# A selective-scan layer: ten instead of eight of a batch's products with C on GpSimd, and a new order of all five instruction streams

**Trace summary.** How to read it: one execution, slowest core, us unless ns; L and a number is a source line. 1 busy time by engine, 2 the same in 40 slices (tenths; PEclk the granted TensorE clock), 3 DMA queues, 4 the chain that set the end, 5 groups by cost and what they waited for, 6 DMA issues and landing times. The chain is left out here.

```text
span 700.1 us, 10548 instructions
## 1 busy us (share of the span) xinstructions
PE 593.3 (85%) x3486; PEld 459.6 (66%) x3486; DVE 614.2 (88%) x1122; ACT 564.2 (81%) x822; POOL 567.5 (81%) x385
## 2 busy tenths in 40 slices
PE   7278766889998989889998989899997987799895
PEld 4155654567766876667766876677765875677684
DVE  2879998899999999989998999999998999995532
ACT  2487685889998999979998999899998899883521
POOL 1199987869989999879989799889988899964353
PEclk9659997899999999999999999999999999999998
DMA  8641642055021801065012802075003820010000
GB/s 244 258 170 75 249 191 75 4 209 228 1 76 65 337 40 76 4 223 229 7 69 80 342 34 75 5 298 214 1 4 122 338 68 0 1 31 1 15 1 16
DMA packets 28422, 78.41 MB, mean 112 GB/s; under 512 B 4144, under 2 KB 19664, under 8 KB 20176
## 3 DMA queue, kind: packets, MB, share of 16 engines
q1 hardware_dynamic: 28368, 77.74, 30.0%
HBM read 75.11 MB, written 2.62 MB: 111 GB/s over the span
## 5 line engine op out<-in xcount | busy, mean ns | idle before, releaser
L366 POOL TENSOR_TENSOR hb<-u,b_all 128x1024 f32<-128x1024 f32 x128 | 301.8, 2373 | 3.2 <-PE y_ps L1071 2.5
L756 DVE TENSOR_TENSOR_SCAN s_ps<-s_ps,hb 128x512 f32<-128x512 f32 x192 | 230.8, 1217 | 8.3 <-POOL hb L366 5.2
L442 ACT ACT_TABLE_LOAD x149 | 191.2, 1283 | 3.4 <-PEq L1286 0.8
L528 ACT ACTIVATE s_ps<-dt,a_neg 128x512 f32<-128x512 f32 x256 | 168.9, 684 | 20.9 <-DVE hb L765 17.0
L1071 PE MATMUL y_ps<-ident,hb 128*128 128x128 f32 x1024 | 153.9, 284 | 13.0 <-POOL hb L375 7.7
L1071 PEld LDWEIGHTS y_ps<-ident,hb 128*128 128x128 f32 x1024 | 124.8, 147 | 41.2 <-issue 12.1
L384 POOL TENSOR_TENSOR act<-act,w_feat 128x512 f32<-128x512 f32 x88 | 113.0, 1285 | 45.1 <-DVE act L851 44.9
L765 DVE TENSOR_TENSOR hb<-s_ps,c_all 128x512 f32<-128x512 f32 x192 | 129.9, 678 | 1.4
L595 ACT ACTIVATE silu_g<-g_ps 128x512 f32<-128x512 f32 (+1 forms) x112 | 66.9, 598 | 41.5 <-PE g_ps L1123 40.6
L851 DVE TENSOR_TENSOR act<-silu_g,u_ps 128x512 f32<-128x512 f32 (+1 forms) x112 | 75.7, 676 | 25.5 <-PE u_ps L1123 24.4
L1170 PE MATMUL f_ps<-w_down,act 128*128 128x128 f32 x704 | 93.9, 278 | 1.1 <-POOL act L384 1.1
(11 more groups left out here) (135 smaller groups left out, 890.1 us busy)
## 6 DMA issues: line engine op xcount, KB each, us to landing
c_all<-bc_dram SPq DMA_DIRECT2D x32, 1024.0 KB, 5.0
b_all<-bc_dram SPq DMA_DIRECT2D x32, 1024.0 KB, 7.5
xln<-in_L_attn_x_dram SPq DMA_DIRECT2D x8, 256.0 KB, 2.8
x<-in_L_attn_x_dram SPq DMA_DIRECT2D x8, 256.0 KB, 2.9
out_dram<-y_out SPq DMA_DIRECT2D x8, 256.0 KB, 5.5
c_all<-in_L_ffn_wg_dram SPq DMA_DIRECT2D x1, 704.0 KB, 6.0
c_all<-in_L_ffn_wu_dram SPq DMA_DIRECT2D x1, 704.0 KB, 6.2
w_down<-in_L_ffn_wd_dram SPq DMA_DIRECT2D x1, 704.0 KB, 5.2
```

The lines of the kernel that those rows point to most:

```text
L366: G.tensor_tensor(hb[:, n % SLOTS:n % SLOTS + 2], u[:, h].unsqueeze(1).broadcast_to([P, 2, L]), b_all[:, s:s + 2], ALU.mult).then_inc(bu_r ...
L442: A.preload_act_table_set(name)
L528: A.activation(s_ps[:, n % BANKS], dt[:, h], ACT.Exp, scale=a_neg[:, h, s:s + 1]).then_inc(dA_ready, 1)
L756: V.tensor_tensor_scan(h_of, s_ps[:, n % BANKS], hb[:, n % SLOTS], 0.0, ALU.mult, ALU.add).then_inc(scan_done, 1)
```

**Starting point.**

| | before |
|---|---|
| median of 3 runs | 701.51 us (699.31 to 702.26) |
| profiled execution | 701.95 us, span 700.1 us |
| VectorE (DVE) busy | 614.2 us, 88% |
| TensorE (PE) busy | 593.3 us, 85% |
| GpSimd (POOL) busy | 567.5 us, 81% |
| ScalarE (ACT) busy | 564.2 us, 81% |
| mean granted TensorE clock | 0.951 |

**Task.**

```python
x = x + layernorm(mamba(layernorm(x)))          # x: 8 batches of 512 tokens x 128
x = x + layernorm(moe(layernorm(x)))
# mamba, for each of 256 channels and 16 states, over 512 tokens:
    xz = x @ W_in; xi, z = split(xz); xc = silu(conv4(xi) + conv_b)
    dt_r, Bp, Cp = split(xc @ W_x); dt = softplus(dt_r @ W_dt + b_dt)
    h = exp(dt * A) * h + dt * B * xc           # step by step along the tokens
    y = sum over states of h * C
    out = ((y + xc * D) * silu(z)) @ W_out
# moe: 8 experts of 176, top 2, and shared experts of 352 together
    out = sum_e w_e * (silu(x @ wg_e) * (x @ wu_e)) @ wd_e + (silu(x @ swg) * (x @ swu)) @ swd
```

**Change tried.** The states whose product with C is on GpSimd were each fourth one (1, 5, 9, 13 of 16, in both halves); now they are 1, 5, 7, 9 and 13, ten units of 32. The function on_pool also decides where the scan writes and what frees a PSUM bank. The lists of all five engines are put in another order; SyncE's, one iteration ahead of where it was, now has the store of a batch before the store of B and C and before the next load of c's first group. The work in all is the same. The diff, without most of the lists of ScalarE and TensorE:

```diff
@@ -39,6 +39,7 @@
     UNITS = NH * NS
     BANKS = 3
     SLOTS = 12
+    POOL_STATES = (1, 5, 7, 9, 13)
     QE = P // NE
     SHARED = [min(P, FS - P * j) for j in range((FS + P - 1) // P)]
     NSH = len(SHARED)
@@ -199,17 +200,17 @@
             return 0 <= b < NB
 
         def on_pool(k):
-            return k % 4 == 1
+            return k % NS in POOL_STATES
 
         def pool_units(n):
 
-            return (n + 2) // 4
+            return len(POOL_STATES) * (n // NS) + sum(s < n % NS for s in POOL_STATES)
 
         def vec_units(n):
             return n - pool_units(n)
 
         def run(iteration):
-            for i in range(-2, NB + 3):
+            for i in range(-3, NB + 3):
                 iteration(i)
 
         block = ctx.enter_context(nc.Block())
@@ -291,19 +292,19 @@
                 sp.dma_start(tokens(out[b]), y_out[:]).then_inc(y_stored, 16)
 
             def iteration(i):
-                ahead, nxt, cur, old, older, oldest = i + 2, i + 1, i, i - 1, i - 2, i - 3
-                load_c(cur, 1)
-                load_b(cur, 1)
-                load_b(cur, 2)
-                load_c(cur, 2)
-                load_b(cur, 3)
-                load_x(ahead)
-                load_c(cur, 3)
-                store_bc(nxt)
+                far, ahead, nxt, cur, old, older, oldest = i + 3, i + 2, i + 1, i, i - 1, i - 2, i - 3
                 load_c(nxt, 0)
-                store_y(oldest)
                 load_xres(cur)
                 load_b(nxt, 0)
+                load_b(nxt, 1)
+                load_b(nxt, 2)
+                load_c(nxt, 1)
+                load_c(nxt, 2)
+                load_b(nxt, 3)
+                load_x(far)
+                load_c(nxt, 3)
+                store_y(older)
+                store_bc(ahead)
 
             run(iteration)
             sp.wait_ge(y_stored, 16 * NB)
@@ -384,12 +385,12 @@
                 G.tensor_tensor(act[:, n % AR], act[:, n % AR], w_feat[:], ALU.mult).then_inc(actw_ready, 1)
 
             def iteration(i):
-                ahead, nxt, cur, old, older, oldest = i + 2, i + 1, i, i - 1, i - 2, i - 3
+                far, ahead, nxt, cur, old, older, oldest = i + 3, i + 2, i + 1, i, i - 1, i - 2, i - 3
                 bu(cur, 2)
                 weigh(older, 6)
-                bu(cur, 3)
                 times_c(cur, 1)
                 weigh(older, 7)
+                bu(cur, 3)
                 bu(cur, 4)
                 times_c(cur, 5)
                 bu(cur, 5)
@@ -397,20 +398,21 @@
                 add_relu(cur, 1)
                 scales_o(old)
                 weigh(older, 9)
+                times_c(cur, 7)
+                weigh(older, 10)
                 bu(cur, 6)
-                weigh(older, 10)
                 scales_x1(old)
+                make_u(cur, 1)
+                bu(cur, 7)
+                weigh(older, 11)
                 times_c(cur, 9)
-                make_u(cur, 1)
-                weigh(older, 11)
-                bu(cur, 7)
                 bu(cur, 8)
+                times_c(cur, 13)
                 weigh(older, 12)
+                bu(cur, 9)
                 weigh(older, 13)
-                bu(cur, 9)
-                times_c(cur, 13)
+                scales_x(ahead)
                 bu(cur, 10)
-                scales_x(ahead)
                 times_c(cur, 17)
                 scales_f(older)
                 bu(cur, 11)
@@ -420,10 +422,11 @@
                 bu(cur, 14)
                 bu(cur, 15)
                 add_relu(nxt, 0)
+                times_c(cur, 23)
                 weigh(old, 3)
+                make_u(nxt, 0)
+                weigh(old, 4)
                 times_c(cur, 25)
-                weigh(old, 4)
-                make_u(nxt, 0)
                 bu(nxt, 0)
                 weigh(old, 5)
                 times_c(cur, 29)
@@ -601,7 +604,10 @@
                 normalize(f_ps, f_ps, rsG, nmG, fn_ready)
 
             def iteration(i):
-                ahead, nxt, cur, old, older, oldest = i + 2, i + 1, i, i - 1, i - 2, i - 3
+                far, ahead, nxt, cur, old, older, oldest = i + 3, i + 2, i + 1, i, i - 1, i - 2, i - 3
+                discount(old, 29)
+                discount(old, 30)
+                discount(old, 31)
                 silu_tile(older, 6)
                 silu_z(cur, 0)
                 discount(cur, 0)
...
@@ -883,64 +886,62 @@
                 scan(cur, 7)
                 stats_o(old)
                 times_up(older, 9)
-                times_c(cur, 7)
                 scan(cur, 8)
+                times_c(cur, 8)
                 times_up(older, 10)
-                times_c(cur, 8)
                 add_x(old)
                 stats_x1(old)
+                times_up(older, 11)
                 scan(cur, 9)
-                times_up(older, 11)
                 scan(cur, 10)
                 scan(cur, 11)
                 times_c(cur, 10)
                 scan(cur, 12)
                 times_c(cur, 11)
+                times_up(older, 12)
                 stats_x(ahead)
                 times_c(cur, 12)
                 scan(cur, 13)
-                times_up(older, 12)
                 scan(cur, 14)
                 scan(cur, 15)
                 times_c(cur, 14)
-                times_up(older, 13)
                 scan(cur, 16)
                 times_c(cur, 15)
+                times_up(older, 13)
                 split_tokens(old)
                 times_c(cur, 16)
                 scan(cur, 17)
                 scan(cur, 18)
+                times_c(cur, 18)
+                scan(cur, 19)
+                router_max(old)
                 stats_f(older)
-                times_c(cur, 18)
-                router_max(old)
-                scan(cur, 19)
                 gate_y(cur, 0)
                 times_up(old, 0)
                 router_weights(old)
                 times_c(cur, 19)
                 scan(cur, 20)
+                times_c(cur, 20)
+                scan(cur, 21)
                 times_up(old, 1)
-                scan(cur, 21)
-                times_c(cur, 20)
                 scan(cur, 22)
+                times_c(cur, 22)
                 add_x1(older)
-                times_c(cur, 22)
+                times_up(old, 2)
                 scan(cur, 23)
-                times_up(old, 2)
-                times_c(cur, 23)
+                make_dt(nxt, 0)
                 scan(cur, 24)
-                make_dt(nxt, 0)
                 times_up(old, 3)
+                times_c(cur, 24)
                 scan(cur, 25)
-                times_c(cur, 24)
                 times_up(old, 4)
                 scan(cur, 26)
                 scan(cur, 27)
                 times_c(cur, 26)
                 scan(cur, 28)
                 times_c(cur, 27)
+                times_c(cur, 28)
                 times_up(old, 5)
-                times_c(cur, 28)
                 scan(cur, 29)
                 scan(cur, 30)
                 times_c(cur, 30)
@@ -977,7 +978,7 @@
 
             def misc_free(name, b):
                 i, at = b - misc[name][0], uses.index(name)
-                earlier = [(n, j + misc[n][0]) for j in range(-3, i) for n in uses]
+                earlier = [(n, j + misc[n][0]) for j in range(-4, i) for n in uses]
                 earlier += [(n, i + misc[n][0]) for n in uses[:at]]
                 earlier = [(n, before) for n, before in earlier if live(before)]
                 if earlier:
@@ -1175,97 +1176,97 @@
             busy(WARM)
 
             def iteration(i):
-                ahead, nxt, cur, old, older, oldest = i + 2, i + 1, i, i - 1, i - 2, i - 3
+                far, ahead, nxt, cur, old, older, oldest = i + 3, i + 2, i + 1, i, i - 1, i - 2, i - 3
                 gate_tile(older, 7)
+                sum_unit(old, 30)
+                down(older, 5)
+                sum_unit(old, 31)
                 sum_unit(old, 29)
-                sum_unit(old, 30)
-                sum_unit(old, 31)
+                up_tile(older, 7)
                 project_z(cur, 1)
-                up_tile(older, 7)
-                start_y(cur, 0)
                 project_dt(cur, 1)
                 gate_tile(older, 8)
+                start_y(cur, 0)
                 down(older, 6)
-                sum_unit(cur, 1)
                 up_tile(older, 8)
                 sum_unit(cur, 0)
-                down(older, 7)
+                sum_unit(cur, 1)
                 sum_unit(cur, 2)
                 sum_unit(cur, 3)
+                down(older, 7)
                 transpose_y(old, 1)
                 sum_unit(cur, 4)
                 gate_tile(older, 9)
                 project_out(old)
-                sum_unit(cur, 5)
...
```

More of the change, by code:

```diff
@@ L626, in iteration @@
                 discount(cur, 9)
+                discount(cur, 10)
                 take_xnT(nxt)
-                discount(cur, 10)
                 discount(cur, 11)
@@ L637, in iteration @@
                 discount(cur, 16)
+                silu_conv(nxt, 1)
                 silu_tile(older, 13)
```

(67 more changed lines are left out.)

**Estimate beforehand.** VectorE was taken as the bound, GpSimd close behind. Products (1.4 us) and store wait (about 2.0 us) free at most 3.4 us a batch, 27 us over eight; about half comes through: 701.5 - 12.5 = 689 us, range 680 to 700 us.

**After the run.** Change in run time: -1.2%.

The changed kernel takes 695.04 us (median of 4 runs, 692.65 to 695.8) against 701.88 us beside it; the ratio is 0.9883 (95% interval 0.9843 to 0.9923). Timed again it took 692.75 us against 702.9 us, ratio 0.9837 (0.9801 to 0.9872).

The account below looks back on a forecast made before the run.

Parts of the forecast that it names:

- VectorE bounds the steady stretch: Steady batches: VectorE the bound with 76.8 us of work in a 77.8 us batch, GpSimd close behind at 70.9 us.
- The store's wait goes: At add_x1: its wait for the previous batch's store, about 2.0 us a batch, should go with the store issued earlier.
- The two products are worth 1.4 us a batch: Products with C: two a batch leave VectorE at 678 ns each, freeing 1.4 us; GpSimd gains 2.6 us.
- the filling and the draining of the pipeline give nothing: Start and end of the kernel, outside the steady stretch: no gain expected there.
- GpSimd sets the limit on the gain: GpSimd's idle gaps behind dt and act, some 5.7 us a batch, take 2.6 us more only if the new order fills them.
- half of the sum would come through: Whole kernel: about half of 27 us gained, as TensorE and ScalarE also have little room.
- The other way that was named: GpSimd's act and dt waits stay, bu comes 2.6 us later, scans wait: about 708 us; chance of slower 0.12.

**Why the prediction was right in its direction, and wrong in its sum.**

**The outcome and its main cause.** The time fell from 701.88 to 695.04 us (ratio 0.9883), and in a second measurement from 702.9 to 692.75 us (0.9837). The main cause is the work taken from VectorE, two of a batch's products with C, in lists in which VectorE is the bound; the store's new place gives the rest. With the new lists and the store ahead, but only eight products on GpSimd, the kernel had 0.9955 of the time before, and with ten 0.9883 and 0.9837: 0.7% and 1.2%, 5 and 8 us. With the store's place as before the same step went from 1.0028 to 0.9884, which is 1.4% or 10 us. These kernels didn't all run on one chip, each stands beside the kernel before on its own, so the step is known to some us only; their profiled spans differ by 5.3 to 7.8 us (703.4 to 698.1 us with the store's place as before, 699.8 to 693.7 and 692.0 us with the store ahead). The new lists alone gave nothing (1.0028). Batches of these kernels without a wait for the store or for data, at the full granted clock, take 76.73 us with eight and 75.53 us with ten. At a lower granted clock they were longer: in the changed kernel, batches at 0.98 took 76.17 and 76.56 us, so that not every batch gave 1.2 us. VectorE's time in a batch, each instruction counted from its start to the next one's, less waits:

| us in one batch | batch | scans | products with C | the rest | waits |
|---|---|---|---|---|---|
| old lists, eight | 76.31 | 36.58 | 14.38 | 24.59 | 0.76 |
| old lists, ten | 76.27 | 36.65 | 13.22 | 24.65 | 1.75 |
| new lists, eight | 76.72 | 37.16 | 14.44 | 24.35 | 0.77 |
| new lists, ten (the change) | 75.53 | 37.15 | 13.27 | 24.35 | 0.76 |

All four have the store ahead. The granted clock was 1.00 in these batches but the second, where it was 0.98.

**VectorE bounds the steady stretch: right in the new lists, but not alone in the old.** In the changed kernel it waits 0.76 us in such a batch. In the old lists 1.2 us less work for it left the batch as long as it was (76.31 and 76.27 us). The figures behind the step were rough: the 76.8 us of work in a batch were the busy time of the whole span over eight, where VectorE is busy 74.5 us in a batch of the kernel before, and the 77.8 us held 1.84 us of waiting for the store, without which a batch took 76.3 us.

**The store's wait goes: right in kind, and here the sum failed.** That add_x1 would no longer wait for the store of the batch before came true: no such wait is left in the changed kernel. The prediction took 2.0 us a batch for it and counted that in all eight batches, so that, with 1.4 us for the products, 3.4 us times eight made 27 us. The trace had four such waits, 7.9 us in all, so the two terms could not pass 8 x 1.4 + 7.9 = 19 us. Nor was each microsecond of that wait worth one. With the store moved alone the kernel took 699.55 us against 705.35 us (0.9925): 5 to 6 us, the rest turning into waits for ScalarE and TensorE. That one moved line is over half of the gain that the whole change showed at first (0.9883). In the new lists the wait for the store is shorter: put back in the changed kernel, it came to four waits of 2.9 us in all. What the store's place is worth there lies between nothing and 5 us: with ten products 697.67 us (0.9884) against 695.04 and 692.75 us (0.9883 and 0.9837), with eight 705.17 us (1.0028) against 701.8 us (0.9955), again not all on one chip.

**The two products are worth 1.4 us a batch: nearly right, with a condition that it missed.** The products on VectorE fall from 14.44 to 13.27 us in a batch, 0.6 us for each, as starts follow each other closer than the durations say. In the new lists the whole of it shortens the batch at the full clock. In the old lists it shortens nothing measurable: moved there, with the store ahead, they left 699.2 us where the store alone had 699.55 us, and VectorE's waits grew from 0.76 to 1.75 us in the batches of the table. So the offload pays in the new lists and not in the old ones, though alone the new lists gave 705.17 us against 702.9 us (1.0028). Which part of the new order does it is not shown.

**The price of the new lists was not foreseen.** They put five more scans directly ahead of their own products. Each such scan costs 1.25 us instead of 1.13 us, and the scans of a batch went from 36.58 to 37.16 us. The rest fell by 0.24 us, so with eight products a batch takes 76.7 us instead of 76.3 us. The prediction also held that the filling and the draining of the pipeline give nothing; the filling takes back something. The last step of the first batch's router weights starts at 147.14 us instead of 144.33 us, and at 146.7 to 148.2 us in every other kernel with the new lists. From there to the same step of the seventh batch the profiled executions of the changed kernel and the one before took 454.53 us and 462.99 us, and the remainder 92.03 us and 92.78 us: +2.81 - 8.46 - 0.75 is the 6.4 us between the spans.

**GpSimd sets the limit on the gain: half right.** Its 2.6 us more fit into its gaps, as the prediction asked: from 160 to 560 us its waits fell from 34.7 to 14.5 us, and those for VectorE's dt and act are gone. But it is not the new order that filled them. With the new lists, the store ahead and eight products GpSimd still waited 31.0 us, 15.7 us of them for act; the two products themselves took up that room. The wait for dt went largely with the store: with that alone moved in the old lists it fell from 16.3 to 6.2 us. Nor does the new list simply put bu and times_c ahead of weigh: bu of 7 and 9 and the product of 13 moved ahead of a weigh, but bu of 3 and 6 and the product of 25 behind one. And the bound stayed VectorE; GpSimd is busy 73.05 of the 75.53 us. That half of the sum would come through was a guess. The forecast of 689 us, 12.5 us faster, stood 3.8 to 6 us from the measured times because a sum that was too large was halved, which is luck. The other way that was named, that GpSimd's waits stay, its bu comes later and the time goes to 708 us, did not happen: no wait of VectorE for bu is listed from 160 to 560 us.

The Trainium skill, Perfetto Trace Analysis, section "Optimizing Scalar/DVE Operations", says that offloading from a saturated VectorE may make sense, but that GpSimd and VectorE share an SBUF read port, so that moving work between those two might not help. Here it did help: the products kept 682 ns on VectorE (678 before) and 1281 ns on GpSimd (1278 before).

**What to carry to other kernels.**

A wait is multiplied by how often the trace shows it, not by the number of iterations, and part of a removed wait returns where the next engine is almost as full. Work taken from the bound engine pays only in an order that keeps that engine fed: the same two products gave 0 us a batch in one order and 1.2 us in another. When an order is written for an engine with hardly any idle time, an unrelated instruction between a scan and its own product saves 0.12 us by these traces; no run changed that alone.

**What the runs showed of the hardware that was not expected.**

A scan followed by its own product mostly starts it 1.24 to 1.26 us later, against 1.11 to 1.14 us for other work, in the steady batches of the traces before and after alike. The Trainium skill, VectorE: DVE Perf Modes, section "The DRAIN you can't avoid", reports that a chain of copies takes the same time whether a semaphore follows each one or only the last. For a scan, another instruction, this case measures 0.12 us more where the next instruction waits for it, and the measurement decides here.

A longer batch often goes with a dip of TensorE's granted clock, though TensorE isn't the bound. Of 13 executions of the kernel before on one chip, the fastest took 700.77 us at a mean granted clock of 0.953 and the longest 706.35 us at 0.930. With the store moved alone, two neighbouring batches took 76.31 and 76.41 us and the next one, at a mean granted clock of 0.96, took 78.04 us (each line: stretch, length, busy time of TensorE, its weight loads, VectorE, ScalarE and GpSimd, granted clock, DMA share, GB/s):

```profile
221.83:298.14 76.31, 68.87 (x424) 53.81 (x424) 74.53 (x138) 71.72 (x105) 70.69 (x48) 1.00 0.32 122
298.14:374.55 76.41, 69.97 (x424) 54.95 (x424) 74.54 (x139) 71.81 (x105) 70.67 (x48) 0.98 0.32 122
374.55:452.59 78.04, 71.61 (x424) 55.83 (x424) 74.75 (x138) 71.90 (x105) 70.80 (x48) 0.96 0.33 119
```

Within the third of them, the granted clock fell from 1.00 to 0.50, which are the two levels of 2.4 and 1.2 GHz:

```profile
360.00:374.90 14.90, 13.35 (x87) 10.64 (x87) 14.21 (x38) 13.35 (x21) 13.72 (x11) 1.00 0.03 6
377.00:383.00 6.00, 6.00 (x17) 3.65 (x17) 5.72 (x7) 5.87 (x10) 5.44 (x3) 0.50 0.57 209
```

TensorE was busy 13.35 of the 14.9 us up to 374.9 us; then, just ahead of the fall, it waited 1.45 us for the router's weights and 0.77 us for ScalarE. The old lists with ten products had such a batch of 77.64 us at 0.96, and the changed kernel with the store put back one of 77.16 us at 0.96, of which 0.78 us is a wait for the store. The last batch ahead of the drain, which has less work, took 76.53 us at 0.91 with the store moved alone. That the dip causes the longer batch is not shown: the lines stand side by side, and no run changed the clock alone.
